# The first norm's moments and roots in three groups of tiles

**Profile.** How to read it: one execution, slowest core, us unless ns; L and a number is a source line. 1 busy time by engine, 2 the same in 40 slices (tenths; PEclk the granted TensorE clock), 3 DMA queues, 4 the chain that set the end, 5 groups by cost and what they waited for, 6 DMA issues and landing times.

```text
span 701.6 us, 12831 instructions
## 1 busy us (share of the span) xinstructions
PE 629.4 (90%) x4574; PEld 534.2 (76%) x4574; DVE 470.3 (67%) x1220; ACT 385.7 (55%) x610; POOL 305.6 (44%) x336
## 2 busy tenths in 40 slices
PE   4768688899798999999999889899988989999995
PEld 4546467788687788887788777889877764999995
DVE  6996988777966956656956654648557784555552
ACT  4333356577566767776757525444465432665751
POOL 3463846669683353743246224011041422454642
PEclk9988979999989999999999999999999999999998
DMA  7501232443634233423434343334222173945600
GB/s 195 183 16 66 74 135 84 166 171 137 240 150 146 95 121 133 139 91 122 165 121 161 140 151 135 121 126 161 91 93 104 44 266 117 311 172 182 222 16 29
DMA packets 43480, 94.54 MB, mean 135 GB/s; under 512 B 3535, under 2 KB 24399, under 8 KB 42400
## 3 DMA queue, kind: packets, MB, share of 16 engines
q1 hardware_dynamic: 41360, 87.64, 36.5%
q0 software_dynamic: 2064, 6.16, 2.5%
HBM read 72.96 MB, written 21.04 MB: 134 GB/s over the span
## 4 chain that ended last, share of the span: by engine, by line
PE 62%; DVE 25%; issue 7%; ACT 4%; DMA 1%; ACTq 0%; POOL 0%; SPq 0%; DVEq 0%; POOLq 0%
PE psum L1679 40%; PE psum L2236 7%; PE psum L1795 2%; PE psum L2163 2%; PE psum L1765 2%; DVE x_all L1174 2%; DVE work L1154 2%; PE psum L1759 2%; DVE work L1138 1%; DVE work L1035 1%; PE psum L1742 1%; DVE work L1139 1%; DVE arena L1163 1%; PE psum L1802 1%; PE psum L1719 1%
## 5 line engine op out<-in xcount | busy, mean ns | idle before, releaser
L1679 PE MATMUL psum<-arena 128*128 128x256 f32 (+1 forms) x2544 | 438.6, 330 | 24.3 <-DVE x_all L1174 7.0
L1679 PEld LDWEIGHTS psum<-arena 128*128 128x128 f32 x2544 | 375.7, 194 | 69.8 <-issue 8.2
L2277 POOL TENSOR_TENSOR diag<-neg_ident,work 128x1024 fp32r<-128x1024 f32 x32 | 60.9, 1904 | 106.7 <-DVE work L1101 99.6
L1154 DVE TENSOR_TENSOR work<-work,psum 128x512 f32<-128x512 f32 x64 | 43.8, 685 | 68.8 <-PE psum L1679 48.6
L2320 POOL TENSOR_TENSOR arena<-work,arena 128x512 fp32r<-128x512 f32 x34 | 43.8, 1289 | 91.5 <-ACT arena L669 91.5
L669 ACT ACTIVATE arena<-work 128x512 fp32r<-128x512 f32 x64 | 40.3, 630 | 64.4 <-DVE work L1154 57.0
L1174 DVE SCALAR_TENSOR_TENSOR x_all<-psum,w_exp,x_all 128x256 f32<-128x256 f32 x128 | 55.8, 477 | 28.5 <-PE psum L1679 27.9
L662 ACT ACTIVATE work<-psum 128x512 f32<-128x512 f32 x64 | 38.1, 595 | 36.5 <-PE psum L1679 35.9
L2236 PE MATMUL psum<-arena 128*128 128x256 f32 x384 | 47.9, 284 | 0.0
L623 ACT ACTIVATE work<-psum 128x1024 f32<-128x1024 f32 x32 | 32.9, 1027 | 26.5 <-PE psum L1765 22.2
L2236 PEld LDWEIGHTS psum<-arena 128*128 128x128 f32 x384 | 46.5, 191 | 0.0
(11 more groups left out here) (211 smaller groups left out, 884.6 us busy)
## 6 DMA issues: line engine op xcount, KB each, us to landing
arena<-kept SPq DMA_DIRECT2D x24, 1024.0 KB, 5.6
work<-in_w SPq DMA_DIRECT2D x16, 1024.0 KB, 7.6
kept<-arena SPq DMA_DIRECT2D x8, 1536.0 KB, 6.0
arena<-kept SPq DMA_DIRECT2D x24, 512.0 KB, 4.9
work<-in_w SPq DMA_DIRECT2D x8, 768.0 KB, 8.2
slots<-fill POOLq DMA_DIRECT2D x1, 2080.0 KB
work<-in_ctxT SPq DMA_DIRECT2D x8, 256.0 KB, 3.0
work<-in_ctxT SPq DMA_DIRECT2D x4, 512.0 KB, 5.6
```

The lines of the kernel that those rows point to most:

```text
L1154: dve.tensor_tensor(gu[i % 2], gu[i % 2], ps[:, UP, :], ALU.mult).then_inc(hm, 1)
L1679: mm = pe.matmul(dst, left(i, k), right(j, k), start=(n == 0), stop=(n == 3 * K2 - 1))
L2277: pool.tensor_tensor(diag, neg_ident[:, :].rearrange("p (o q) -> p o q", o=1).to_broadcast([P, 8, P]), mx[u % 2].rearrange("p (h o) -> p h ...
```

**Timings so far.**

- time, median of 3 runs (lowest to highest): 704.65 us (704.33 to 704.98)
- the profiled execution, its time and span: 703.35 us, 701.6 us
- busy: TensorE matmul, VectorE, ScalarE, GpSimd: 629.4, 470.3, 385.7, 305.6 us
- chain that ended last: TensorE, VectorE, issue, ScalarE: 62%, 25%, 7%, 4%
- granted TensorE clock, mean: 0.969 of full speed

**Task.**

```python
def _layernorm(x, axis=-1, eps=1e-05):
    m = jnp.mean(x, axis=axis, keepdims=True)
    v = jnp.var(x, axis=axis, keepdims=True)
    return (x - m) / jnp.sqrt(v + eps)

# first attention: 16 heads of 16, k and v from ctx_1024, one 128x128 mask
query = _split_heads(q @ Wq.T + bq)
key_ = _split_heads(k @ Wk.T + bk)
value = _split_heads(v @ Wv.T + bv)
scores = jnp.einsum('bhqd,bhkd->bhqk', query, key_) / jnp.sqrt(D_K)
scores = jnp.where(mask == 0, NEG, scores)
attn = jax.nn.softmax(scores, axis=-1)
return combine_heads(einsum('bhqk,bhkd->bhqd', attn, value)) @ Wo.T + bo

x = x + tanh(g_xattn[0]) * attention0(_layernorm(x), ctx_1024, ctx_1024, mask)
x = x + tanh(g_ffn[0]) * eight_gated_experts(_layernorm(x))
x = x + tanh(g_xattn[1]) * attention1(_layernorm(x), ctx_1024, mask1)
x = x + tanh(g_ffn[1]) * top1_experts(_layernorm(x))
```

**Modification.** The moments and roots of the first norm are kept in tiles of their own for all 16 tiles, and are computed in three groups: tiles 0 and 1, and tiles 2 to 5, before the loop; tiles 6 to 15 in step 2, their root at its end. Steps 1, 3, 4, 7, 8 and 11 then only normalise. GpSimd's two roots go. On VectorE the mask tables move ahead of the second group's moments; the padding of the value tiles goes to GpSimd, first thing, with a wait of the addition for it; the scaling of one bias row moves from step 0 to step 2, with the fill row. On GpSimd the masked keys of half 1 move behind the second diagonal. On SyncE the mask is loaded ahead of the second x transfer, which brings four tiles in place of two.

```diff
@@ SyncE
             ctx0_load(1)
-            x_load(1, 2, 4)
             sp.dma_start(mask0_raw, ...).then_inc(s_mask0, 16)
+            x_load(1, 2, 6)
             weights(3)
...
-            x_load(2, 4, B)
+            x_load(2, 6, B)
@@ VectorE, functions
-            def values_ready():
-                for p in range(2):
-                    su.done(dve.memset(v0[p][:, :, :, DH + 1:32], 0.0))
-                    su.done(dve.memset(v0[p][:, :, :, DH:DH + 1], 1.0))
             def bias_ready():
                 dve.wait_ge(s_tanh, 1)
                 dve.tensor_scalar(bo0r, bo0r, tgate[:, 0:1], None, ALU.mult).then_inc(s_bo, 1)
+
+            def fill_ready():
                 dve.tensor_scalar(bv1r, bv1r, tgate[:, 1:2], None, ALU.mult).then_inc(s_bo, 1)
...
             def moments0(h):
-                dve.wait_ge(s_x[min(h, 2)], 16)
+                dve.wait_ge(s_x[(0, 1, 1, 2, 2, 2, 2, 2)[h]], 16)
                 for i in range(2):
                     vs.done(dve.bn_stats(stats[:, i, :], x_all[:, 2 * h + i, 0:D]))
                 dve.wait_ge(vs.sem, vs.last)
                 for i in range(2):
-                    vs.done(dve.bn_aggr(mv[:, i, :], stats[:, i, :]))
+                    vs.done(dve.bn_aggr(mv0[:, 2 * h + i, :], stats[:, i, :]))
                 dve.wait_ge(vs.sem, vs.last)
-            def root0():
-                reciprocal_root(dve, step, mv[:, 0:2, 1:2]..., rstd[:, 0:2], newton[:, 0:2])
+            def root0(first, tiles):
+                sel = slice(first, first + tiles)
+                reciprocal_root(dve, step, mv0[:, sel, 1:2]..., rstd0[:, sel], rt[0][:, 0:tiles], rt[1][:, 0:tiles])
...
             def v_add(h, bank):
                 dve.wait_ge(pj_v, h + 1)
+                if h < 2:
+                    dve.wait_ge(padded, 2 * h + 2)
@@ VectorE, before the loop
-            norm0(0)
+            moments0(0)
+            root0(0, 2)
+            normalise0(0)
             constants_ready()
...
             xn_low(0, TL)
-            norm0(1)
             masks_ready()
+            moments0(1)
+            moments0(2)
+            root0(2, 4)
+            normalise0(1)
             maximum(0)
             dve.wait_ge(su.sem, su.last)
             q_low(0, DN)
             k_low(1, GA)
             xn_low(1, TL)
             weights_low(3)
-            values_ready()
@@ VectorE, steps 0 to 3
                 maximum(2 * b + 1)
+                if b == 2:
+                    moments0(3)
+                    moments0(4)
                 if b:
                     o_normalise(b - 1)
-                if b % 2:
-                    moments0(nxt)
-                else:
+                if b == 2:
+                    moments0(5)
+                    moments0(6)
+                if b % 2 == 0:
                     q_low(nxt, GA)
                 if b:
                     o_low(b - 1)
-                if b % 2:
-                    root0()
                 maximum(2 * b + 2)
                 if b % 2:
                     normalise0(nxt)
...
-                if b == 1:
-                    fill_ready()
...
                 else:
                     v_add(nxt, UP)
+                if b == 2:
+                    moments0(7)
+                    root0(6, 10)
+                    fill_ready()
@@ VectorE, steps 4 to 16
-                if norm_at(b):
-                    if b in ROOTS:
-                        moments0_for_gpsimd(norm_at(b))
-                    else:
-                        moments0(norm_at(b))
...
-                if norm_at(b) and b not in ROOTS:
-                    root0()
...
                 if norm_at(b):
-                    if b in ROOTS:
-                        dve.wait_ge(rooted, ROOTS.index(b) + 1)
                     normalise0(norm_at(b))
@@ GpSimd
-                if b in ROOTS:
-                    root0(b)
...
+            for p in range(2):
+                pool.memset(v0[p][:, :, :, DH + 1:32], 0.0).then_inc(padded, 1)
+                pool.memset(v0[p][:, :, :, DH:DH + 1], 1.0).then_inc(padded, 1)
             ctx0_low(0)
...
             diagonals(0)
-            k_masks(1)
             for b in range(STEPS):
                 if b < B:
                     diagonals(2 * b + 1)
+                if b == 0:
+                    k_masks(1)
```

More of the change, by code:

```diff
@@ L136, in block_kernel @@
         tgate = sb("tgate", 4)
-        rscratch = sb("rscratch", 2)
+        mv0 = sb("mv0", 2 * B).rearrange("p (n s) -> p n s", s=2)
+        rstd0 = sb("rstd0", B)
         arena = sb("arena", ARENA, F32R)
@@ L260, in block_kernel, with reciprocal_root @@
         ORDER0 = (1, 2, 0, 3)
-        def reciprocal_root(dve, step, var, r, t):
+        def reciprocal_root(dve, step, var, r, t, u):
             step(dve.tensor_scalar(t, var, EPS, None, ALU.add))
@@ L265, in reciprocal_root @@
             for _ in range(3):
-                step(dve.tensor_tensor(u := scratch[:, 0:r.shape[1]], r, r, ALU.mult))
+                step(dve.tensor_tensor(u, r, r, ALU.mult))
                 step(dve.scalar_tensor_tensor(u, u, -0.5, t, ALU.mult, ALU.mult))
@@ L299, in block_kernel @@
         xb_ok = sem("x_with_bias")
-        mom, rooted = sem("moments_ready"), sem("root_ready")
-        rt_step = Steps(sem("gpsimd_root_step"), 0)
+        padded = sem("values_padded")
         vs = Steps(sem("vector_step"), 0)
@@ L392, in norm_at @@
             return h if h < NH else 0
-        ROOTS = [b for b in range(2 * GB, STEPS) if norm_at(b)]
         def runs(n):
@@ L1020, in bias_ready @@
                 dve.tensor_scalar(bo0r, bo0r, tgate[:, 0:1], None, ALU.mult).then_inc(s_bo, 1)
+            def fill_ready():
                 dve.tensor_scalar(bv1r, bv1r, tgate[:, 1:2], None, ALU.mult).then_inc(s_bo, 1)
-            def fill_ready():
                 su.done(dve.memset(fill[:, 0:ROW - 1], 0.0))
@@ L1032, in small_ready, with normalise @@
                 dve.wait_ge(su.sem, su.last)
-            def normalise(b, n, dst, done):
-                dve.tensor_scalar(dst, x_all[:, b, 0:D], mv[:, n, 0:1], rstd[:, n:n + 1], ALU.subtract, ALU.mult
-                                  ).then_inc(done, 1)
+            def normalise(b, mean, r, dst, done):
+                dve.tensor_scalar(dst, x_all[:, b, 0:D], mean, r, ALU.subtract, ALU.mult).then_inc(done, 1)
             def moments0(h):
-                dve.wait_ge(s_x[min(h, 2)], 16)
+                dve.wait_ge(s_x[(0, 1, 1, 2, 2, 2, 2, 2)[h]], 16)
                 for i in range(2):
@@ L1043, in moments0 @@
                 for i in range(2):
-                    vs.done(dve.bn_aggr(mv[:, i, :], stats[:, i, :]))
+                    vs.done(dve.bn_aggr(mv0[:, 2 * h + i, :], stats[:, i, :]))
                 dve.wait_ge(vs.sem, vs.last)
[L1047 to L1052, removed]
-            def root0():
-                reciprocal_root(dve, step, mv[:, 0:2, 1:2].rearrange("p n o -> p (n o)"), rstd[:, 0:2], newton[:, 0:2])
+            def root0(first, tiles):
+                sel = slice(first, first + tiles)
+                reciprocal_root(dve, step, mv0[:, sel, 1:2].rearrange("p n o -> p (n o)"), rstd0[:, sel], rt[0][:, 0:tiles],
+                                rt[1][:, 0:tiles])
             def normalise0(h):
@@ L1060, in normalise0 @@
                 for i in range(2):
-                    normalise(2 * h + i, i, xn0[i], ln0)
-            def norm0(h):
-                moments0(h)
-                root0()
-                normalise0(h)
+                    t = 2 * h + i
+                    normalise(t, mv0[:, t, 0:1], rstd0[:, t:t + 1], xn0[i], ln0)
             def xn_low(h, bank):
@@ L1141, in norm1 @@
                     dve.wait_ge(x1t, b)
-                normalise(b, 2, xn1, ln1)
+                normalise(b, mv[:, 2, 0:1], rstd[:, 2:3], xn1, ln1)
             def x1_low(b):
@@ L1264, in root_a @@
                 reciprocal_root(dve, step, mvA[:, sel, 1:2].rearrange("p n o -> p (n o)"), rstdA[:, sel],
-                                newtonA[:, 0:groups * GB])
+                                newtonA[:, 0:groups * GB], scratch[:, 0:groups * GB])
                 dve.scalar_tensor_tensor(shiftA[:, sel], mvA[:, sel, 0:1].rearrange("p n o -> p (n o)"), -1.0, rstdA[:, sel],
@@ L1455, in root_b @@
                 r = x_all[:, sel, D:D + 1].rearrange("p n o -> p (n o)")
-                reciprocal_root(dve, step, mvB[:, :, 1:2].rearrange("p n o -> p (n o)"), r, newtonB)
+                reciprocal_root(dve, step, mvB[:, :, 1:2].rearrange("p n o -> p (n o)"), r, newtonB, scratch[:, 0:GB])
                 dve.scalar_tensor_tensor(x_all[:, sel, D + 1:D + 2], mvB[:, :, 0:1], -1.0, x_all[:, sel, D:D + 1],
@@ L2320, in h_low @@
                 pool.tensor_tensor(hT[n % 2][1][:, m, :], gu[i % 2], hT[n % 2][0][:, m, :], ALU.subtract).then_inc(hl, 1)
[L2322 to L2343, removed]
             def x_with_bias(b):
```

**Effect.** The edit hardly moved the run time (-0.44%).

The changed kernel took 701.47 us (median of 20 executions, 697.98 to 704.07) against 704.93 us of the kernel before on the same chip; the ratio is 0.9956 (95% interval 0.9938 to 0.9974), 3.1 us less. Two later sittings, each beside the kernel before, gave 702.04 against 706.97 us (0.9940, 0.9917 to 0.9963) and 702.57 against 704.85 us (0.9947, 0.9915 to 0.9979). The prediction was 697 us. Single executions of the changed kernel lie up to 6 us apart (of the kernel before up to 15 us), and slower ones mostly have the lower mean granted clock (changed kernel: 0.974 at 697.98, 0.964 at 703.88 us), so medians of 5 to 12 executions are good to 2 or 3 us and landmarks in the traces are needed beside them. In ratios, executions in a disturbed state are left out.

The account below looks back on a forecast made before the run. Up to about 100 us VectorE's serial program was taken to set the pace, then TensorE, busy nine tenths. Gains of 2.5 + 4 + 1.5 = 8 us, less some 0.5 us for collisions, gave 697.0 us, range 692.0 to 702.5.

Parts of the forecast that it names:

- some 0.5 us lost to new collisions: No place fixed: about 0.5 us of the summed gain was expected to be lost to new collisions.
- steady part: After the head: two roots go, 14 us less on VectorE; with TensorE nearly full, 1 to 2 us of it counted.
- ahead of the loop and step 0: Before the loop: memsets off VectorE, masked keys moved, tables before moments; together 2 to 3 us saved.
- step 1: Step 1 of the loop: the root from 40.02 to 43.28 and 1 us of moments leave the chain, about 4 us saved.
- steps 2 and 3: Step 2 gains about 8 us of work, half fitting into VectorE's waits for TensorE; the rest cancels step 3's gain.
- 1 us for the padding: Before the first loop: two pairs of memsets leave VectorE, from 26.89 to 27.86, 1.0 us on the chain.
- 1.2 us for the masked keys: Query's low-half products, 3.78 us beside GpSimd and 2.21 us without: about 1.2 us comes back once the masked keys move.
- the tables' saving: Before the loop: tables before moments save the first maximum's 1 us wait; two more tiles of moments cost about as much.
- the second collision: Later pass of the low-half products: part of the collision with the masked keys may return there; no size given.

Follow-up runs that it names:

- half 3 early with fillers: Changed kernel with steady norms as before, half 3's moments in step 1 and its root alone in step 2, plus 32 filler matmuls on TensorE: 695.22 us, 0.9875.
- half 3 ahead of the loop: Changed kernel with steady norms as before, half 3 joining the group ahead of the loop, no moments or root in step 2: 698.75 us, 0.9883.
- one group in step 4 with fillers: Changed kernel with moments and one eight-tile root of halves 4 to 7 in step 4, only half 3's in step 2, plus 34 filler matmuls: 695.97 us, 0.9883.

**Why the prediction was wrong.**

Forecast were some 7.5 us less; by the ratios 3.1 us came in the first sitting (701.47 against 704.93 us), 4.2 and 3.7 us in two others. The direction was right. The term that failed was the last one, "some 0.5 us lost to new collisions": one collision, near 514 us, takes back 3.8 us of a lead that the first trace of the changed kernel had brought to 7.6 us. That this lead came close to the forecast is in part luck: the terms up to maximum 9 were 2.7 us too large in sum, that of the steady part 2.3 us too small.

Landmarks for the count are the 32 maxima of the scores, one for each unit of eight heads, numbered from 0; step b begins with maximum 2b + 1. Term by term, from the first trace of each kernel:

| stretch | forecast | seen |
|---|---|---|
| ahead of the loop and step 0 (to maximum 3) | 2.5 | 1.4 |
| step 1 (to maximum 5) | 4 | 3.6 |
| steps 2 and 3 (to maximum 9) | 0 | -1.2 |
| steady part (to maximum 31) | 1.5 | 3.8 |
| the rest | -0.5 | -3.8 |
| sum | about 7.5 | 3.8 |

The rest is a loss of 5.2 us at the collision and in the 10 us at 1.2 GHz behind it, less 1.4 us that come back where the kernel before has 3.4 us at 1.2 GHz of its own. It was -3.8 us in the second trace of the changed kernel and -3.9 us in the third as well. The steady part was 3.8 us in the second, but 1.2 us in the third, which took 2.8 us longer between maxima 9 and 15.

**The main cause.** In the second layer's beginning GpSimd adds a bias to four tiles and then subtracts the high half of the context, while VectorE subtracts the high half of the last expert's hidden values; the two subtractions start within 0.1 us of each other. In the kernel before, VectorE's began 0.08 us earlier and took 0.69 us. In the changed kernel it began 0.10 us later and took 2.79 us, until 0.55 us behind the end of GpSimd's; TensorE waited 2.28 us for the sum behind it, and its clock then was at 1.2 GHz for 10 us. The change touches nothing there. What changed is the start of GpSimd's work behind ScalarE, 1.02 us in place of 0.73 us. With it an operation of VectorE on 4 columns, beside GpSimd's addition, took 0.41 in place of 0.16 us, and that is what put VectorE's subtraction behind GpSimd's. Over 20 traces of 16 programs the two kinds are cleanly apart: eleven with the 0.69 us subtraction needed 173.2 to 174.6 us from there to VectorE's last operation, nine with the 2.79 us one 175.3 to 178.2 us. Repeated traces of one program always fell on the same side. The timed medians point the same way: the three groups without the moves ahead of the loop, 2.4 us behind the changed kernel at maximum 9 but with the short subtraction, took 699.87 us where the changed kernel beside it took 702.57 us. A kernel that holds all else equal and only keeps the two subtractions apart was not run, so the size of 2 us (the collision) to 3.8 us (with the clock behind it) rests on the traces, not on an edit. The Trainium skill, page "SBUF — State Buffer", section "Who interferes with whom", says that a VectorE instruction with two SBUF inputs contends with a GpSimd instruction that reads SBUF, that the shared ports are an exclusive lock, and that the order of issue decides who blocks. The traces agree: VectorE took 0.69 us when first, and GpSimd then 2.85 us; with VectorE 0.10 us behind they took 2.79 and 2.34 us.

**Ahead of the loop** the forecast was 2.5 us: 1 us for the padding, 1.2 us for the masked keys, and the tables' saving used up by two more tiles of moments. By maximum 2 only 0.3 us of this was left. The products of the first low half took 2.22 in place of 3.78 us, and the padding was gone. But the mask tables, moved into a time when GpSimd works, took 2.1 in place of 0.5 us, and the second low half collided with the moved keys (3.28 in place of 2.21 us). The forecast had named the second collision and missed the first. The rest of the 1.4 us goes with a move that the sum had left out: the second bias row's scaling, 1.98 us in step 0 before, went to step 2, where it took 0.35 us. With the tables put back the time did not rise (701.09 against 702.57 us), with the keys put back it did (704.64 us, intervals that overlap). The moves alone took 2.0 us off the kernel before (702.37 against 704.36 us).

**Step 1** went as forecast: the root and a pair of moments were on the chain, 3.6 us.

**Steps 2 and 3.** The forecast let half of some 8 us of new work in step 2 fit into waits of VectorE and took the other half as paid by 4 us saved in step 3. In the traces step 2 (maximum 5 to 7) took 3.3 us more (18.09 against 14.76 us), and from there to maximum 9 only 2.1 us were saved (13.73 against 15.81 us). The waits that the forecast read (1.64 us ahead of the output norm of step 2) were there because TensorE was at 1.2 GHz in that stretch of the profiled execution. At 2.4 GHz the wait was 0.36 us, and two pairs of moments that cost 0.4 us at the lower clock cost 1.7 us. With the late moments and the wide root out of step 2 and the steady norms back in, the kernel took 697.63 and 698.35 us; with them left in as well 702.22 us. By the ratios to the kernel before (0.9943 against 0.9898 and 0.9919, with intervals that overlap) the placement costs some 2 to 3 us.

**The steady part** was undervalued, not overvalued. "TensorE is nearly full there" led to 1 to 2 us. The root of step 7 alone took 4.7 us in the kernel before, with its operations stretched beside GpSimd, and held up the normalised tiles and the projections behind them: from the maximum of unit 15 to that of unit 19 the eleven traces without steady roots took 57.8 to 58.2 us, the nine with them 60.8 to 63.1 us. This is 3 us of relief from an engine that was two thirds busy beside one that was nine tenths busy. It can't be seen in the times of the changed kernel because the collision takes as much back: with the steady norms put back and all else kept, 702.22 against 702.04 us.

**What was not the cause.** TensorE's clock in the head. 54 filler matmuls in its waits took 3.7 us off the kernel before (704.78 to 701.09 us), 39 took 3.2 us off the changed one (702.04 to 698.87 us): much the same from both.

**What stays open.** Why GpSimd starts 0.29 us later there in some programs. All nine have the padding memsets and no roots on GpSimd (308 instructions in the changed kernel); the groups alone (304) and all with GpSimd's roots (336 and 340) have 0.73 or 0.74 us. No run was made to find the reason. Open too is which of the fastest variants is best: half 3 early with fillers 0.9875, half 3 ahead of the loop 0.9883, one group in step 4 with fillers 0.9883, with intervals of 0.4% to each side. All three are well below the kernel before; the changed kernel had 0.9940 to 0.9956, and the intervals of the last two just touch its own.

**What to carry to other kernels.**

Waits in a profile that lie in a stretch at the lower clock are poor room for new work, since they can be gone in the next execution (here 1.64 us at 1.2 GHz, 0.36 us at 2.4 GHz): look at the granted clock of the stretch before placing anything in a wait. An engine two thirds busy can hold back one that is nine tenths busy, so read the serial passage (root, normalised tiles, projection) and not the shares. And when a gain is made but does not arrive, follow a landmark that every variant has through the whole trace: here the lead was 7.6 us at 512 us and 3.4 us some fourteen us later, at instructions that nobody had edited.

**What the runs showed of the hardware that was not expected.**

- A start 0.18 us later relative to GpSimd's turned a VectorE subtraction of 0.69 us into one of 2.79 us, and each program fell on its side in every trace taken of it (three of the changed kernel, two each of the groups alone and of the steady norms put back).
- GpSimd's first operation behind a wait of 36 us began either 0.73 to 0.74 or 1.02 to 1.03 us after ScalarE's, and nothing in between, by program.
- VectorE's operations on 2 to 10 columns take 0.17 us alone and up to 1.75 us beside GpSimd (the first of the root in step 7 of the kernel before); the statistics and the 1.2 us maxima keep their length.
- The Trainium skill, page "TensorE: Matmul & The Clock Gate", section "What's actually happening", gives two levels of the clock, 1.2 and 2.4 GHz; every granted clock in these traces is one of the two. Fillers in TensorE's waits raised the mean granted clock of the executions from about 0.969 to 0.978 in the changed kernel and took 3.2 us off its time.
